# A graph layer and an expert layer in one kernel: preparation moved to GpSimd and ScalarE, experts' rows cut as 128, 120, 64

### What is the reference?

```python
# x: (1250, 512); 41250 edges; 8 experts, k = 1250 * 2 // 8 = 312 rows each
x = x + gnn(layernorm(x), src, dst, edge_attr_20, edge_weight, edge_attr_3, ...)
x = x + ffn(layernorm(x), Wg, W1, b1, W2, b2)

def gnn(x, idx_i, idx_j, f_ij, rcut_ij, r_ij, ...):
    xs, xv = x[:, :C] @ W_in2f_s, einsum(x[:, C:], W_in2f_v)
    u = r_ij / norm(r_ij)                      # one direction per edge
    h = shifted_softplus(f_ij @ Wf1 + bf1)
    W = (h @ Wf2 + bf2) * rcut_ij[:, None]
    # products of xs[idx_j], xv[idx_j], u and W
    agg = segment_sum(products, idx_i, n)
    ...

def ffn(x, Wg, W1, b1, W2, b2):
    S = softmax(x @ Wg)
    G, I = top_k(S.T, 312)                     # each expert picks 312 rows
    hmid = gelu(x[I] @ W1 + b1)                # 312 x 512 @ 512 x 1024
    out = hmid @ W2 + b2                       # 312 x 1024 @ 1024 x 512
    return zeros_like(x).at[I].add(G * out)
```

### What was edited?

- Edge lengths, directions and the scaling of the weights move from VectorE to GpSimd; the reciprocal stays on VectorE, between them. The normalised x is written by ScalarE. `squares` moves into `prod`.
- TensorE's table blocks wait for the input weights alone (`s_win`); the wait for all weights comes after the tenth block.
- The lists are made two experts ahead, after layer one, and GpSimd gathers two ahead.
- The 312 rows are cut as 128, 120 and 64. In the last chunk the two halves of the 512 output columns are computed for the same 64 rows, into partitions 0 to 63 and 64 to 127 of one bank, 256 columns each; bias, gate and the adding to `out` follow that layout (`out` seen as half rows).

```diff
+ROWS = (128, 120, 64)
+ROW_AT = (0, 128, 248)
+HTAIL = ROWS[2]
+HALVES = 2
+RANKS = CAP + HTAIL
...
 # @block.gpsimd, preparation
+                def lengths():
+                    pool.wait_ge(s_edges, 16)
+                    link(nc.gpsimd.tensor_tensor(squares[:, 0:3, :]..., vec, vec, ALU.mult))
+                    ... two adds, then pool.sem_inc(s_sq, 1)
+                def directions():
+                    pool.wait_ge(s_rt, 1)
+                    pool.wait_ge(s_recip, 1)
+                    ... four steps of 323 elements
+                    link(nc.gpsimd.tensor_tensor(vec, vec, out_.unsqueeze(2).to_broadcast([P, NCOLS, 3]), ALU.mult))
+                    pool.wait_ge(s_local, 1)
+                    link(nc.gpsimd.tensor_copy(unsorted[:, :, R_LOCAL], planes[:, 1, :]))
+                    pool.sem_inc(s_vec, 1)
+                def weights():
+                    pool.wait_ge(s_small, 16 * (10 + QUAD))
+                    link(nc.gpsimd.tensor_scalar(w_in[:, :, :], w_in[:, :, :], 1.0 / math.sqrt(FDIM), None, ALU.mult))
+                    pool.sem_inc(s_win, 1)
+                    ... the steps that were VectorE's, on nc.gpsimd
+                    pool.sem_inc(s_cps, 1)
+                    pool.wait_ge(s_cps, 3)
+                    link(nc.gpsimd.tensor_tensor(crow, crow, c_raw..., ALU.add))
+                    for n in range(3):
+                        ... cast, copy, subtract
+                    pool.sem_inc(s_wready, 1)
+                lengths()
+                directions()
+                weights()
                 pool.wait_ge(s_table, 16 * (BLOCKS // 2))
                 nc.gpsimd.memset(sums, 0.0).then_inc(s_zero, 1)
 # @block.scalar
+                act.wait_ge(s_norm, 1)
+                for t in range(BLOCKS):
+                    nc.scalar.activation(x_sb[0:BP, t, :], x_sb[0:BP, t, :], ACT.Identity, bias=shift[0:BP, t:t + 1],
+                                         scale=rstd[0:BP, 2, t:t + 1]).then_inc(s_xn, 1)
+                act.wait_ge(s_cps, 2)
+                nc.scalar.copy(c_raw, ps_d[0:96, :]).then_inc(s_cps, 1)
 # @block.vector
-                lengths()
+                dve.wait_ge(s_rt, 1)
+                nc.vector.reciprocal(squares[:, 1, :], squares[:, 0, :]).then_inc(s_recip, 1)
                 map_tiles()
-                directions()
...
-                for t in range(BLOCKS):
-                    nc.vector.tensor_scalar(x_sb[0:BP, t, :], ...).then_inc(s_xn, 1)
-                ... the weights
+                link(nc.vector.scalar_tensor_tensor(out=shift[0:BP, :], in0=mv[0:BP, :, 0], scalar=-1.0,
+                                                    in1=rstd[0:BP, 2, :], op0=ALU.mult, op1=ALU.mult))
+                dve.sem_inc(s_norm, 1)
                 for j in range(NCOLS):
                     column_one_hots(j)
 # @block.tensor
-                pe.wait_ge(s_wready, 2)
+                pe.wait_ge(s_win, 1)
                 for t in range(BLOCKS):
                     table_block(t)
...
 # experts, GpSimd
                 gather(0, 0)
                 gather(1, 1)
+                gather(2, 0)
                 add_rows(0, 0)
-                with pool.Fori(0, EXPERTS // 2 - 1) as i:
+                settle(0)
+                with pool.Fori(0, EXPERTS // 2 - 2) as i:
                     for slot in (1, 0):
                         e = 2 * i + 2 - slot
-                        gather(e + 1, 1 - slot)
-                        settle(e - 1)
+                        gather(e + 2, slot)
                         add_rows(e, slot)
+                        settle(e)
...
 # experts, VectorE
-                        take_list(2 * i + slot + 1, 1 - slot)
                         rank_one_hots(2 * i + slot + 2)
                         transposed(2 * i + slot + 1, 1 - slot)
+                        take_list(2 * i + slot + 2, slot)
                         take_gates(2 * i + slot + 1, 1 - slot)
                         biased(2 * i + slot, slot, i)
 # experts, TensorE: layer_two, for each chunk c and each f
+                            rows = hid[:, slot, f, ROW_AT[c]:ROW_AT[c] + ROWS[c]]
+                            if c < RCH - 1:
+                                last = nc.tensor.matmul(PS[0:ROWS[c], 3 + c, :], rows, dn_w[slot][:, f, :],
+                                                        start=f == 0, stop=f == FK - 1)
+                                continue
+                            for n in range(HALVES):
+                                last = nc.tensor.matmul(PS[n * HTAIL:(n + 1) * HTAIL, 3 + c, 0:HID // 2], rows,
+                                                        dn_w[slot][:, f, n * HID // 2:(n + 1) * HID // 2],
+                                                        start=f == 0, stop=f == FK - 1)
...
-                def expert(e, slot, body, ahead):
-                    if ahead is not None:
-                        list_of(e + 1)
+                def expert(e, slot, body, ahead, listed=True):
                     layer_one(e, slot, body, ahead)
+                    if listed:
+                        list_of(e + 2)
                     layer_two(e, slot, body)
 
                 list_of(0)
+                list_of(1)
```

More of the change, by code:

```diff
@@ L149, in build @@
         prod = sb("prod", [P, PRING, PRODS, FDIM])
+        squares = prod[:, 2:4, :, :].rearrange("p a b c -> p (a b c)")[:, 0:4 * NCOLS].rearrange("p (k j) -> p k j", k=4)
         oneh = sb("oneh", [P, PRING, 4, WIDE])
@@ L169, in build @@
         iota_f = sb("iota_f", [P, WIDE])
-        iota_h = sb("iota_h", [P, TILES], F16)
+        iota_h = sb("iota_h", [P, RANKS], F16)
+        half_of = sb("half_of", [P, 1])
         tile_i = sb("tile_i", [P, TCOLS], I32)
@@ L178, in build @@
         crow = gath[0:96, 2, :].rearrange("p (k f) -> p k f", k=4)
+        c_raw = gath[0:96, 4, :]
         cpart = gath[0:96, 3, :].bitcast(BF16)[:, 0:4 * FDIM].rearrange("p (k f) -> p k f", k=4)
@@ L190, in build @@
         mv = sb("mv", [P, BLOCKS, 2])
+        shift = sb("shift", [P, BLOCKS])
         rstd = sb("rstd", [P, 3, BLOCKS])
@@ L213, in build @@
         s_sq = sem("s_sq")
+        s_var = sem("s_var")
+        s_norm = sem("s_norm")
+        s_local = sem("s_local")
         s_rt = sem("s_rt")
@@ L221, in build @@
         s_wready = sem("s_wready")
+        s_win = sem("s_win")
+        s_recip = sem("s_recip")
         s_cps = sem("s_cps")
@@ L311, in build @@
         at_oh = 2 * (FK + HK) * CAP
[L312 to L315, removed]
+        rank_oh = region_s[0:BP, at_oh:at_oh + BLOCKS * RANKS // 2].bitcast(BF16).rearrange("p (t r) -> p t r", t=BLOCKS)
+        ex_rows = region_x[:, 0:2 * RCH * HID].rearrange("p (a c h) -> p a c h", a=2, c=RCH)
+        bd_at = 2 * RCH * HID
+        bd_sb = region_x[:, bd_at:bd_at + 2 * HID].rearrange("p (a h) -> p a h", a=2)
+        bd_half = region_x[:, bd_at + 2 * HID:bd_at + 3 * HID].rearrange("p (a h) -> p a h", a=2)
+        y_sb = gath_f[:, :].rearrange("p (a c h) -> p a c h", a=2, c=RCH)
+        out_half = out.rearrange("n (s c) -> (n s) c", s=HALVES)
         GE = BLOCKS * EXPERTS
@@ L331, in build @@
         rest = sb("rest", [BP, EXPERTS, BLOCKS])
[L332 to L336, removed]
+        gate = sb("gate", [P, 2, RCH])
+        gate_sum = sb("gate_sum", [P, RCH])
+        ex_list = sb("ex_list", [P, 2, RCH, TOK])
+        idx_e = sb("idx_e", [P, 2, RCH], I32)
+        idx_add = sb("idx_add", [P, 2, RCH], I32)
         def load_up(sp, e, slot, part):
@@ L401, in _ @@
                                         base=0, pattern=[[-1, P]], channel_multiplier=1).then_inc(s_const, 1)
+                def lengths():
+                    pool.wait_ge(s_edges, 16)
+                    vec = unsorted[:, :, R_VEC:R_VEC + 3]
+                    link(nc.gpsimd.tensor_tensor(squares[:, 0:3, :].rearrange("p k j -> p j k"), vec, vec, ALU.mult))
+                    link(nc.gpsimd.tensor_tensor(squares[:, 3, :], squares[:, 0, :], squares[:, 1, :], ALU.add))
+                    link(nc.gpsimd.tensor_tensor(squares[:, 3, :], squares[:, 3, :], squares[:, 2, :], ALU.add))
+                    pool.sem_inc(s_sq, 1)
@@ new lines, in directions @@
+                def directions():
+                    pool.wait_ge(s_rt, 1)
+                    vec = unsorted[:, :, R_VEC:R_VEC + 3]
+                    out_, v, tmp = squares[:, 1, :], squares[:, 3, :], squares[:, 2, :]
+                    pool.wait_ge(s_recip, 1)
+                    link(nc.gpsimd.tensor_tensor(tmp, out_, out_, ALU.mult))
+                    link(nc.gpsimd.tensor_tensor(tmp, tmp, v, ALU.mult))
+                    link(nc.gpsimd.tensor_scalar(tmp, tmp, -0.5, 1.5, ALU.mult, ALU.add))
+                    link(nc.gpsimd.tensor_tensor(out_, out_, tmp, ALU.mult))
+                    link(nc.gpsimd.tensor_tensor(vec, vec, out_.unsqueeze(2).to_broadcast([P, NCOLS, 3]), ALU.mult))
+                    pool.wait_ge(s_local, 1)
```

(115 more changed lines are left out.)

23 lines of the change are left out of this document (5 added, 18 removed).

### What did one profiled run look like?

How to read it: one execution, slowest core, us unless ns; L and a number is a source line. 1 busy time by engine, 2 the same in 40 slices (tenths; PEclk the granted TensorE clock), 3 DMA queues, 4 the chain that set the end, 5 groups by cost and what they waited for, 6 DMA issues and landing times. The chain is left out here.

```text
span 1647.9 us, 29145 instructions
## 1 busy us (share of the span) xinstructions
PE 1417.2 (86%) x7353; PEld 834.6 (51%) x7353; DVE 1170.9 (71%) x3170; ACT 876.2 (53%) x2326; POOL 762.6 (46%) x752
## 2 busy tenths in 40 slices
PE   0078786999999999999999999999982699999997
PEld 0044333555555655555555555555761555555553
DVE  8898995989899988898998888888766311111110
ACT  0068786777777777777777777777430111111111
POOL 0000104777777777777777777777100111111111
PEclk9999997999999999999999999999995699999999
DMA  5201001444444444444443444435232144444411
GB/s 220 128 26 39 1 1 44 109 121 118 118 120 121 108 121 117 120 133 121 121 120 105 107 108 108 108 106 103 41 139 88 42 139 138 138 137 135 131 27 16
DMA packets 62324, 166.59 MB, mean 101 GB/s; under 512 B 14739, under 2 KB 21283, under 8 KB 61637
## 3 DMA queue, kind: packets, MB, share of 16 engines
q0 software_dynamic: 43904, 106.09, 25.6%
q1 hardware_dynamic: 18364, 59.89, 10.0%
HBM read 147.83 MB, written 18.08 MB: 101 GB/s over the span
## 5 line engine op out<-in xcount | busy, mean ns | idle before, releaser
L892 PE MATMUL PS<-prod,oneh 128*64 128x256 f32 x2064 | 477.4, 382 | 27.3 <-DVE region_s L764 26.9
L412 POOL DMA_INDIRECT recs<-rec_d,inv_i x344 | 343.0, 997 | 196.4 <-issue 178.1
L424 POOL DMA_INDIRECT gath<-table_d,recs x344 | 343.2, 998 | 106.5 <-issue 85.0
L892 PEld LDWEIGHTS PS<-prod,oneh 128*64 128x64 f32 x2064 | 269.1, 137 | 170.7 <-DVE prod L753 48.7
L885 PE MATMUL PS<-prod,oneh 128*64 128x256 f32 x1376 | 351.0, 392 | 0.0
L506 ACT ACTIVATE oneh<-oneh,recs 128x64 f32<-128x64 f32 x1032 | 283.6, 337 | 118.1 <-DVE oneh L740 112.8
L873 PE MATMUL PS<-wf_sb,h_t 128*128 128x512 f32 x688 | 330.0, 609 | 2.9 <-DVE h_t L731 2.9
L764 DVE TENSOR_TENSOR region_s<-region_s,PS 128x512 f32 x344 | 235.0, 683 | 37.5 <-PE PS L892 27.8
L513 ACT COPY PS<-c_rep 128x512 f32<-128x512 f32 x340 | 198.7, 584 | 80.7 <-DVE prod L753 80.6
L873 PEld LDWEIGHTS PS<-wf_sb,h_t 128*128 128x128 f32 x688 | 117.7, 191 | 144.3 <-issue 141.1
L753 DVE TENSOR_TENSOR prod<-PS,gath 128x384 f32<-128x384 f32 x344 | 188.5, 548 | 0.0
(11 more groups left out here) (239 smaller groups left out, 1523.7 us busy)
## 6 DMA issues: line engine op xcount, KB each, us to landing
region_r<-wu SPq DMA_DIRECT2D x16, 512.0 KB, 4.2
region_r<-wd SPq DMA_DIRECT2D x16, 512.0 KB, 4.7
region_u<-wu SPq DMA_DIRECT2D x16, 512.0 KB, 4.9
region_u<-wd SPq DMA_DIRECT2D x16, 512.0 KB, 6.4
recs<-rec_d,inv_i POOLq DMA_INDIRECT x344, 2.6
gath<-table_d,recs POOLq DMA_INDIRECT x344
region_u<-rec_in SPq DMA_DIRECT2D x1, 5168.0 KB, 15.5
rec_d<-region_u SPq DMA_DIRECT2D x1, 5168.0 KB
```

The costliest lines, as they stand in the source:

```text
L412: nc.gpsimd.indirect_dma_start(out=recs[:, q % RING, k, :], out_offset=None, in_=rec_d, in_offset=bass.IndirectOffsetOnAxis(ap=inv_i[:, t: ...
L424: nc.gpsimd.indirect_dma_start(out=gath[:, t % GRING, :], out_offset=None, in_=table_d, in_offset=bass.IndirectOffsetOnAxis(ap=recs[:, q % ...
L892: return nc.tensor.matmul(to, oneh[:, slot, 1 + i, :], prod[:, slot, P_Q:P_B + i + 1:1 + i, :], start=i == 0, stop=i == 2, skip_group_chec ...
```

### How long did it take before?

| what | value |
|---|---|
| median of 3 runs | 1648.09 us (1646.56 to 1648.4) |
| profiled execution | 1650.11 us, span 1647.9 us |
| busy shares | PE 86%, DVE 71%, ACT 53%, PEld 51%, POOL 46% |
| DVE, edge lengths (L626 to L630) | 49.02 to 52.58 us |
| DVE, directions (L551 to L637) | 53.63 to 58.97 us, of which the reciprocal 2.18 us |
| DVE, weights (L692 to L717) | 74.73 to 86.28 us, of which 2.17 us idle |
| first gather of the main loop (POOL L412) | at 262.13 us |
| experts, 1290 to 1648 us | PE busy 329.5 us |

### Faster or slower?

The kernel now needs 3.1% less time.

The changed kernel took 1597.49 us (median of 8 runs, 1596.51 to 1599.08); the kernel before took 1647.7 us beside it (8 runs). The ratio is 0.969, with a 95% interval of 0.9677 to 0.9704. The forecast was 1595 us; 50 us were gained where 53 were counted.

What follows compares the result with a forecast made beforehand. The prediction took TensorE to bound the experts' stage and VectorE preparation, with the main loop untouched. Gains of 41 and 12 us sum to 53 us, giving 1595 us, range 1582 to 1611.

Steps and rivals of the forecast that it cites:

- The halves overlap: Experts' layer two, last chunk: two halves side by side take 3.5 us instead of 6.92, 27 us for eight experts.
- Gathers two ahead remove 10 us of waits: Experts' stage: with gathers two experts ahead, TensorE's waits for gathered rows behind the first go, 10 us.
- The forecast of 41: Experts' stage, bound by TensorE: 41 us gained in all, of the 53 us forecast.
- Preparation 12 us: Preparation, bound by VectorE, whose column one-hots start only at 86.43 us: 12 us gained.
- the wait until the first columns are taken: Preparation: VectorE's wait until its first columns are taken gives back 3 us of the gain.
- GpSimd getting in the way: Preparation: GpSimd getting in the way gives back 8 us of the gain.
- The way to the other side: Halves don't overlap (27 us less); slow GpSimd steps turn preparation's 12 us into about 30 lost: 1664 us; slower 0.03.

### Why was the prediction right, and which of its terms were not?

The main cause, outright: 40 of the 51 us between the profiles come from the experts' stage, which TensorE bounds, and the largest piece of that is the last chunk of layer two computed as two halves side by side. With that chunk as one matmul of 512 columns the kernel took 1625.1 us instead of 1597.5: 27.6 us (26.5 by the profiled spans). The other 11.9 us come from preparation, where VectorE was the bound; 0.8 us of them were lost again on the way to the experts. The total was forecast as 53 us and measured as 50. The mechanisms were right, but each of the two sums came near by luck, as terms that were missing or mis-sized cancelled.

**The halves overlap: right.** The forecast took from the main loop that a lower and an upper half of 64 partitions pass in 0.22 us a pair, and priced the chunk at 3.5 us instead of 6.92, 27 us for eight experts. It occupies 3.60 us; the same 64 rows by 512 columns in one piece take 7.01 us, so the two halves, in f32, are 1.95 times as fast. The first two chunks rose a little, from 13.74 to 13.91 us, so layer two as a whole gained 3.1 us an expert.

**Gathers two ahead remove 10 us of waits: right, but too small.** The waits behind the first, 10.0 us, are gone as forecast; with the shorter first one, the waits for gathered rows fell from 18.3 to 4.3 us. What was missed is the clock behind such a wait. In the kernel before, two waits of 2.1 us were followed by 3.4 us at half the granted clock (0.51 and 0.53 instead of 1.00); eight matmuls behind each took 4.0 us instead of 2.3. That is another 3.4 us gained. It was also missed that the pieces need each other: with lists and gathers back in the old order and all else kept, the kernel took 1621.2 us, 23.7 us more (19.8 by the spans), because a shorter list lets layer one start sooner while the rows land no sooner, and four waits are then followed by half clock instead of two.

**Not in the sum at all: two terms of the new cut.** The lists' weights became 128 columns wide, and a list went from 1.43 to 0.77 us; the second one is also hidden in the first wait now. Together this is 7 us where the forecast had 3.1. The mean load of a bf16 list at full clock went from 128 to 96 ns as 104 columns became 128; no run changed this width alone. Against it stand the transposes, which slowed from 0.27 to 0.51 us for three, about 10 us over the stage with what they delay (1.9 us of it at the first twelve). With three equal chunks of 104 rows they were back at 0.27, and the kernel took 1615.9 us, 9.2 us less than the one with 128, 120, 64 rows and the last chunk whole; about 8 us of that are the transposes'. The load of 64 rows does not run into its neighbours of 120 and 128.

The stage adds up, each term from the two timelines: layer two 24.8, waits behind the first 10.0, first wait 2.1, clock 3.4, lists 7.0, first 40 matmuls 0.5, end of the kernel 1.5, less 1.9 and 8.0 for the transposes. That is 39.4 us of the measured 40.0. The forecast of 41 was near by luck: about 11 us of gains that it lacked (clock, the lists' rest, the first wait, the end) and about 12 us of costs (the transposes, and 24.8 us for layer two where it had 27) cancel.

**Preparation 12 us: right in the sum, wrong in its parts.** Some 23 us of work left VectorE, and its one-hots started 20.4 us sooner (66.02 instead of 86.43 us). Of these, 8.5 us were lost again before the first gather. The forecast gave 3 us back for the wait until the first columns are taken, and 8 us for GpSimd getting in the way. It was the other way round. At column 16, where its ring is full, VectorE stood 4.0 us behind its steady pace of 0.477 us a column, and 7.5 us at column 20. Its waits for TensorE in this part add up to 6.3 us. Leaving out the nine GpSimd steps beside it, which split the seed row into three bf16 parts, brought the first gather forward by 1.3 us only: the stretched instructions mostly filled time that VectorE would otherwise have waited for TensorE. Contention cost more in a place that the forecast did not consider, earlier: beside GpSimd's lengths, one small copy took 1.69 us where it took 0.18. VectorE's timeline after, around the end of that GpSimd step (17.23 to 25.84 us):

```profile
10.53 13.62 DVE L658 TENSOR_TENSOR_SCAN region_r<-region_x 128x6460 f32<-128x6460 bf16 x1
24.18 1.69 DVE L659 COPY h_t<-region_r 128x20 f32<-128x20 f32 x1
25.90 0.15 DVE L660 COPY h_t<-h_t 128x1 f32<-128x1 f32 x1
25.97 0.84 DVE L661 TENSOR_TENSOR h_t<-h_t 128x19 f32<-128x19 f32 x1
26.96 0.70 DVE L732 CAST iota_f<-iota_i 128x64 f32<-128x64 int32 x1
```

These small instructions put VectorE's chain 2.3 us behind (the steps that follow begin at 30.31 us instead of 28.05). The copy ends just as the GpSimd step does, and the two others that took longer (0.84 us instead of 0.17, 0.70 instead of 0.20) end with GpSimd's next two steps, at 26.77 and 27.61 us. With lengths, directions and weights back on VectorE and all else kept, the copy took 0.18 us and the chain stood at 28.04 us. The two one-hots that took 8.98 us before and 9.07 us after, instead of 0.53, show the same: they end at 170.33 and 158.42 us, and the GpSimd memset beside them, of 8.70 and 8.64 us, at 170.29 and 158.38 us. The way to the other side supposed GpSimd's steps at several times VectorE's. The first multiply, beside VectorE's scan, was: 8.61 us against 1.86. Of the directions, one multiply of 128 x 323 took 0.87 us against 0.50 and the one of 128 x 969 took 1.98 us against 1.17; the scaling of 128 x 256 weights took 0.86 us against 0.28.

**What stays open.** With the old preparation put back, the first gather was 10.9 us later, as it should be, but the kernel took 1614.9 us, 17.4 more: its main loop ran 5.8 us longer at an even pace. That loop is paced by GpSimd, which issues its 688 gathers back to back, 1.30 us each; this is also why the loop passed the gain of preparation on whole. In that kernel a gather instruction took 1005 to 1006 ns instead of 998, which is 5.3 us of the 5.8. Neither the kernel before nor the one after shows this, and no run told why.

### What carries over to other kernels?

Where TensorE bounds a stage and the rows don't fill the last chunk, cut them so that the remainder is 64 rows, and compute its output columns as two halves, one into partitions 0 to 63 and one into 64 to 127 (3.60 us here against 7.01 in one piece); price it from any pair that the trace already shows. Then look at what else the cut touches: here dearer transposes of uneven heights ate about a third of the 27 us, so equal heights for gathers and transposes beside uneven ones for layer two would be the next thing to try. A wait of TensorE can be followed by a stretch at half clock (here it cost about 1.7 us each time, after six of seven waits of 2.0 to 3.0 us) beside its own length, so shortening work ahead of a transfer can make the wait, and the clock, worse unless the transfer is moved too.

### What was not expected of the hardware?

- A transpose with 64 rows between ones of 120 and 128 rows: its weight load stands apart by 0.16 us, and three transposes take 0.51 us; three of 104 rows take 0.27 us.
- Waits of TensorE of 2.0 to 3.0 us were followed by 3.4 us at half the granted clock (0.50 to 0.53), sometimes: waits of 2.10 and 2.15 us in the kernel before, and four in the one with the old order; one of 2.09 us there was not.
- GpSimd's multiply of 128 x 969 f32 took 8.61 us beside VectorE's long scan and 1.98 us for as many elements (other operands) later on; the scan itself kept its 13.62 us. VectorE's one for the lengths had taken 1.86 us. The scan ended at 24.15 us, the multiply 1.7 us later, so it fits these rows that the multiply stood still until the scan ended, and then held up VectorE's copy in its turn; no run tried this by itself.
- GpSimd's gather instructions took 1005 to 1006 ns in one kernel and 997 to 999 ns in the six others, evenly over 688 of them.
